# Segment sums by running sums and border terms by two products, in a graph network on one core

### What does this kernel compute?

```python
m = concat([h[src], w], axis=1)                      # first network, h = x
tmp = relu(m @ W1.T + b1)                            # one message per edge
h_N = segment_sum(tmp, dst, num_segments=N_NODES)
x = layernorm(h + relu(concat([h, h_N], axis=1) @ W2.T))

def conv(x, Wq, bq, Wk, bk, Wv, bv, Ws, bs):         # three layers of this
    logits = sum(q[dst] * k[src], axis=-1) / sqrt(d)
    alpha = softmax of logits over the edges of one dst
    return segment_sum(alpha[:, None] * v[src], dst) + x @ Ws + bs
out = layernorm(x + conv3(conv2(conv1(x))))
```

### What does the change do?

The message product is turned round: weights stationary, 512 edges as columns, so that messages lie with features on the partitions. VectorE then runs one scan per tile along the edges (`running_sums`: state = same * state + message, where `same` is 0 at a segment's first edge), with the state handed from tile to tile; the sums go to DRAM, tile by tile, in that layout. In the destination stage one backward scan per tile (`segment_sums`: state = max(same * state, sum)) stands in for the selection matrix, its products and the four carries; it runs after the means of its iteration. Two masks are written to DRAM at the start and read back per tile. In the layers, `ends` and `fixes` get rows for both chunks of a pair, so that one product of 258 columns does two chunks; four small loads per tile fill them, where there were two.

```diff
@@ PE, source stage
-                    for j in range(J):
-                        c = slice(j * P, (j + 1) * P)
-                        nc.tensor.matmul(bank[4][:, c], wt[:, k, c], w1b_s[:, :], start=j == 0, stop=False)
-                    for j in range(J):
-                        c = slice(j * P, (j + 1) * P)
-                        mm = nc.tensor.matmul(bank[4][:, c], seT[:, k, c], w1a_s[:, :], start=False, stop=j == J - 1)
-                    mm.then_inc(s_e[1], 1)
+                    nc.tensor.matmul(bank[4][:, :], w1b_s[:, :], wt[:, k, :], start=True, stop=False)
+                    nc.tensor.matmul(bank[4][:, :], w1a_s[:, :], seT[:, k, :], start=False, stop=True).then_inc(s_e[1], 1)
@@ ACT, source stage
-                        act.wait_ge(S_out[0][k], slot_count(0, t - 2, k, 2))
-                    nc.scalar.activation(mrow[:, k], chunk_rows(bank[4][:, :]), ACT.Relu).then_inc(s_a[1], 1)
+                        act.wait_ge(summed, count(0, t - 2))
+                    nc.scalar.activation(mT[:, k], bank[4][:, :], ACT.Relu).then_inc(s_a[1], 1)
@@ DVE
+            def running_sums(t):
...
+                dve.wait_ge(s_a[1], count(0, t))
+                dve.wait_ge(same_in[t % 4], slot_count(0, t, t % 4, 4))
...
+                nc.vector.tensor_tensor_scan(sumT[:, k], same[:, t % 4], mT[:, k], sumT[:, 1 - k, T - 1:T] if t else 0.0,
+                                             ALU.mult, ALU.add).then_inc(summed, 1)
+            def segment_sums(t):
...
+                dve.wait_ge(rows_in[t % 4], slot_count(0, t, t % 4, 4))
+                dve.wait_ge(seg_in[t % 4], slot_count(0, t, t % 4, 4))
...
+                nc.vector.tensor_tensor_scan(g1T[:, k, ::-1], same[:, t % 4, ::-1], rr[:, t % 4, ::-1], 0.0,
+                                             ALU.mult, ALU.max).then_inc(t_v[1], 1)
@@ DVE, end of an iteration of the source stage
                 if on(1):
                     chunk_index(i - 1)
+                if on(2):
+                    running_sums(i - 2)
@@ DVE, destination stage
-                    select(i, u % 2, seg[:, u % 4], t_v[0])
...
-                add_carry(0)
                 node_zy(dve, *node)
-                add_carry(1)
...
-                add_carry(2)
                 node_sums(dve, *node)
                 edge_sums(dve, 4, 1, i, u, on, chain, at, ey[:, u % 4])
-                add_carry(3)
...
                 edge_means(dve, 4, 1, i, u, on, chain, at)
+                if on(2):
+                    segment_sums(i - 2)
                 if on(4):
                     place_in_chunk(NT + i - 4)
@@ PE, destination stage
-                    for j in range(J):
-                        mm = nc.tensor.matmul(bank[4 + 2 * k][:, j * P:(j + 1) * P], rr[:, k4, j, :], sel[:, k, j, :],
-                                              start=True, stop=True)
-                    mm.then_inc(t_e[1], 1)
@@ GpSimd, destination stage
-                gp.wait_ge(t_v[1], (t - 1) * 4 + 1)
+                gp.wait_ge(t_v[1], count(0, t - 1))
                 rank_row(r, 0)
-                gp.wait_ge(t_v[1], (t - 1) * 4 + 3)
                 rank_row(r, 1)
@@ SP, layers
-                        sp.dma_start(ends[FIX:2 * FIX, k, :], tail_d[:, t * T:(t + 1) * T].broadcast_to([FIX, T])).then_inc(
-                            fix_in[k], 16)
-                        sp.dma_start(fixes[FIX:2 * FIX, k, :], fix_d[l][:, t * J * (D + 1):(t + 1) * J * (D + 1)]).then_inc(
-                            fix_in[k], 16)
+                        for m in range(2):
+                            sp.dma_start(ends[(m + 1) * FIX:(m + 2) * FIX, k], pair_part(tail_d[:, t * T:(t + 1) * T].broadcast_to(
+                                [FIX, T]), m)).then_inc(fix_in[k], 16)
+                            sp.dma_start(pair_part(fixes[(m + 1) * FIX:(m + 2) * FIX, k], m),
+                                         pair_part(fix_d[l][:, t * J * (D + 1):(t + 1) * J * (D + 1)], m)).then_inc(fix_in[k], 16)
@@ PE, layers
-                        for j in range(J):
-                            nc.tensor.matmul(ps[j // 2][:, j % 2, :], ends[:, k, j * P:(j + 1) * P],
-                                             fixes[:, k, j * (D + 1):(j + 1) * (D + 1)], start=j % 2 == 0, stop=False)
+                        for n in range(2):
+                            nc.tensor.matmul(bank[3 + n][:, 0:2 * (D + 1)], ends[:, k, n, :],
+                                             fixes[:, k, n * 2 * (D + 1):(n + 1) * 2 * (D + 1)], start=True, stop=False)
```

More of the change, by code:

```diff
@@ L133, in gnn_program @@
         U = [nc.dram_tensor(f"u{l}", (2 * NS, D), FP32).ap() for l in range(LAYERS)]
-        msg_d = nc.dram_tensor("msg_d", (NS, D), FP32).ap()
+        sums_d = nc.dram_tensor("sums_d", (NT, P, T), FP32).ap()
+        same_d = nc.dram_tensor("same_d", (2, NS), U8).ap()
         hs_d = nc.dram_tensor("hs_d", (NS, D), FP32).ap()
@@ L209, in gnn_program @@
         ey = phase("ey", [P, 4, J, D])
-        seg = phase("seg", [P, 4, J, 2, P], U8)
+        same = phase("same", [P, 4, T], U8)
         idx_all = phase("idx_all", [P, NC], I32)
@@ L223, in gnn_program @@
         shared.close()
-        ends = sb("ends", [ROWS, 2, T], BF16)
+        ends = sb("ends", [ROWS, 2, J // 2, P], BF16)
         fixes = sb("fixes", [ROWS, 2, J * (D + 1)], BF16)
@@ L251, in gnn_program @@
         ordb, firstb, tailb = phase("ordb", h, U8), phase("firstb", h, U8), phase("tailb", h, BF16)
+        sameb = phase("sameb", [HC, 2, 2, P], U8)
         attr_parts = phase("attr_parts", [P, 3, ATTRS * NS // P], BF16)
@@ L258, in gnn_program @@
         e1T = phase("e1T", [P, 2, T])
-        mrow = phase("mrow", [P, 2, J, D])
+        mT = phase("mT", [P, 2, T])
+        sumT = phase("sumT", [P, 2, T])
         r1, r2 = phase("r1", [P, 2, J, D]), phase("r2", [P, 2, J, D])
@@ L262, in gnn_program @@
         hT = sb("hT", [P, NS])
-        rr = hT[:, (NT - 6) * T:(NT - 2) * T].rearrange("p (a j f) -> p a j f", a=4, j=J)
+        rr = hT[:, (NT - 6) * T:(NT - 2) * T].rearrange("p (a n) -> p a n", a=4)
         eT = hT[:, (NT - 2) * T:].rearrange("p (a n) -> p a n", a=2)
@@ L657, in gnn_program @@
         s_lb, pool_biased = sem("s_lb"), sem("pool_biased")
+        summed, s_sameout = sem("summed"), sem("s_sameout")
+        same_in = [sem(f"same_in{k}") for k in range(4)]
         s_fin = [sem(f"s_fin{k}") for k in range(2)]
@@ L668, in seg_rows, with same_rows, pair_part @@
             return seg_d[bass.ds(t * J, J), :].rearrange("c e -> (c e)").unsqueeze(0).broadcast_to([P, J * 2 * P])
+        def same_rows(n, t):
+            return same_d[n:n + 1, bass.ds(t * T, T)].broadcast_to([P, T])
         def chunk_rows(v):
             return v.rearrange("p (j f) -> p j f", j=J)
+        def pair_part(rows, m):
+            return rows.rearrange("r (q m f) -> r q m f", q=J // 2, m=2)[:, :, m]
         def wait_all(eng, pairs):
@@ L680, in gnn_program @@
         src_end = ([(q[k], in_slot(2, k, 1)) for q in S_out for k in range(2)]
-                   + [(s_lanes, 176), (s_scout, 16), (s_segout, 48)])
+                   + [(s_lanes, 176), (s_scout, 16), (s_segout, 48), (s_sameout, 32)])
         dst_end = [(q[k], in_slot(2, k, 1)) for q in (e1_out,) for k in range(2)] + [(act_hT, NT)]
@@ L781, in gnn_program @@
         bias_raw = hT[0:SPLIT, (NT - 10) * T:(NT - 10) * T + NBIAS]
-        bias_rest = rr.rearrange("p a j e -> p (a j e)")[0:SPLIT, 0:NBIAS]
+        bias_rest = rr.rearrange("p a n -> p (a n)")[0:SPLIT, 0:NBIAS]
         bq_wide = x1[:, 0].rearrange("p j f -> p (j f)")[:, 0:LAYERS * SPLIT]
@@ L833, in src_step @@
                     sp.dma_start(bass.AP(table_d.tensor, P, [[P, HC], [HC * P, 2], [1, P]]), vd[:, :, :]).then_inc(s_table, 16)
+                    for n in range(2):
+                        sp.dma_start(bass.AP(same_d.tensor, n * NS, [[P, HC], [HC * P, 2], [1, P]]), sameb[:, n]).then_inc(s_sameout, 16)
                     for n, b in enumerate((ordb, firstb)):
@@ L861, in src_step @@
                             w_in[k], 16)
[L862 to L866, removed]
+                if on(0):
+                    t, k = i, u % 4
+                    if t == 0:
+                        sp.wait_ge(s_sameout, 32)
+                    if t >= 4:
+                        sp.wait_ge(summed, count(0, t - 4))
+                    sp.dma_start(same[:, k], same_rows(0, t)).then_inc(same_in[k], 16)
                 if on(3):
                     t, k = i - 3, (u - 3) % 2
+                    sp.wait_ge(summed, count(0, t))
+                    settle(sp)
+                    sp.dma_start(sums_d[t], sumT[:, k]).then_inc(S_out[0][k], 16)
                     sp.wait_ge(s_v[0], (i - 2) * 5 + 2)
@@ L888, in dst_step @@
                     t, k = i + 2, (u + 2) % 4
-                    if not isinstance(t, int) or t >= 4:
-                        sp.wait_ge(t_e[1], count(0, t - 4))
+                    if t >= 4:
+                        sp.wait_ge(t_v[1], count(0, t - 4))
```

(39 more changed lines are left out.)

### What did one profiled run look like?

The page is one execution under the profiler, slowest core; times in us unless marked ns, Lnnn a source line. Parts: engine busy times, 40 slices in busy tenths (PEclk is TensorE's granted clock), DMA queues, the critical chain, the costliest instruction groups (busy, mean ns, idle before and its releaser), DMA issues. The chain is left out here.

```text
span 2313.3 us, 52402 instructions
## 1 busy us (share of the span) xinstructions
PE 2071.7 (90%) x14246; PEld 1645.7 (71%) x14246; DVE 2027.9 (88%) x9892; ACT 1684.5 (73%) x3960; POOL 1379.7 (60%) x1415
## 2 busy tenths in 40 slices
PE   4899999999999999898989989989998988899881
PEld 4688888887878787676766667665676666777771
DVE  6899998989999999998888798877899988999993
ACT  2688888888888888866656766557776767788882
POOL 3677777741777777256773276771465652255576
PEclk8999999999999999999999999999999999999996
DMA  7887777765666666356977567886555555555561
GB/s 117 139 230 218 210 221 211 222 202 157 179 186 191 188 189 175 120 163 176 256 228 219 163 178 212 244 234 194 150 176 158 162 149 158 143 179 179 170 205 61
DMA packets 563730, 422.72 MB, mean 183 GB/s; under 512 B 82501, under 2 KB 490609, under 8 KB 563440
## 3 DMA queue, kind: packets, MB, share of 16 engines
q1 hardware_dynamic: 519103, 330.32, 49.9%
q0 software_dynamic: 43904, 88.44, 14.7%
q10 hardware_dynamic: 432, 0.60, 0.1%
HBM read 225.97 MB, written 194.74 MB: 182 GB/s over the span
## 5 line engine op out<-in xcount | busy, mean ns | idle before, releaser
L1011 POOL DMA_INDIRECT er<-u,slot_rows x588 | 567.9, 966 | 429.0 <-issue 302.6
L483 ACT ACTIVATE ob<-zb,fbias,ri 128x128 f32<-128x128 f32 x784 | 320.9, 484 | 2.8 <-DMA out_rows<-ob 2.8
L1120 POOL DMA_INDIRECT out_rows<-hT,logit_c x196 | 195.2, 996 | 174.4 <-issue 172.0
L1024 POOL DMA_INDIRECT found_rows<-table_d,chunk_i x196 | 185.4, 946 | 153.8 <-DVE chunk_i L1652 59.0
L1011 POOL DMA_INDIRECT er<-in_x,src_all x196 | 190.0, 969 | 102.6 <-issue 45.0
L577 DVE TENSOR_SCALAR x<-yb,mv,ri 128x128 f32<-128x128 f32 x784 | 236.3, 369 | 0.0
L763 DVE SCALAR_TENSOR_TENSOR g1T<-bseg,g1T,bank 128x128 f32<-128x128 uint8 x567 | 196.1, 346 | 43.2 <-PE bank L1368 19.9
L1011 POOL DMA_INDIRECT er<-in_x,dst_all x196 | 195.0, 995 | 63.8 <-issue 46.6
L449 ACT ACTIVATE xT<-bank 128x512 f32<-128x512 f32 x196 | 116.5, 595 | 144.5 <-PE bank L381 144.4
L397 PEld LDWEIGHTS bank<-ws_s,h2T 128*128 128x128 f32 x1568 | 206.2, 194 | 7.3
L410 PE MATMUL bank<-w2a_s,xT 128*128 128x128 f32 x1568 | 210.8, 278 | 0.3 <-DVE ri L558 0.3
(11 more groups left out here) (252 smaller groups left out, 5564.3 us busy)
## 6 DMA issues: line engine op xcount, KB each, us to landing
xr<-in_x SPq DMA_DIRECT2D x196, 256.0 KB
u<-e SPq DMA_DIRECT2D x196, 256.0 KB
out_rows<-ob SPq DMA_DIRECT2D x196, 256.0 KB
hs_d<-er SPq DMA_DIRECT2D x147, 256.0 KB
u<-r SPq DMA_DIRECT2D x98, 256.0 KB, 4.0
hr<-hs_d SPq DMA_DIRECT2D x98, 256.0 KB
bseg<-seg_d SPq DMA_DIRECT2D x147, 128.0 KB
msg_d<-mrow SPq DMA_DIRECT2D x49, 256.0 KB
```

Of the source, the lines that this page charges most:

```text
L483: op = nc.scalar.activation(ob[:, k, j, :], zb[:, u % 4, j, :], ACT.Identity, scale=ri[:, u % 4, 0, j:j + 1], bias=fbias[:, u % 4, j:j + 1])
L1011: gp.indirect_dma_start(er[:, t % 4, j, 0:D], None, rows, bass.IndirectOffsetOnAxis(ids[:, t * J + j:t * J + j + 1], 0)).then_inc(done[t % ...
L1024: gp.indirect_dma_start(found_rows[:, k, j, :], None, table_d, bass.IndirectOffsetOnAxis(chunk_i[:, PAIR * r + j:PAIR * r + j + 1], 0)).th ...
L1120: gp.indirect_dma_start(out, bass.IndirectOffsetOnAxis(scat_all[:, t * J + j:t * J + j + 1], 0), hT[:, t * T + j * P:t * T + (j + 1) * P], ...
```

### How fast was the old version?

| | |
|---|---|
| median of 3 runs | 2315.88 us (2313.34 to 2318.01) |
| profiled execution, its own time | 2315.11 us |
| its span | 2313.3 us |
| TensorE busy | 2071.7 us (90%) |
| VectorE busy | 2027.9 us (88%) |
| ScalarE busy | 1684.5 us (73%) |
| GpSimd busy | 1379.7 us (60%) |
| granted TensorE clock, mean | 0.972 |

### What was expected?

The prediction took VectorE to become the source stage's limit and GpSimd's gathers to bound the destination stage. Source +17, destination 0 and borders -10 on 2316 gave about 2323 us; it predicted 2322, range 2293 to 2350.

### Did it help?

The edit cost 4.3% of the run time.

The changed kernel takes 2415.88 us (2404.98 to 2417.14, 4 runs) against 2314.61 us (4 runs): a ratio of 1.043, 95% interval 1.041 to 1.045, so it is slower by 101 us. The forecast was 2322 us, 2293 to 2350.

The account below looks back on a forecast made before the run.

Parts of the forecast that it names:

- The destination stage, counted as nothing gained: Destination stage: GpSimd's gathers leave no room, relief of VectorE and TensorE brings at most some 10 us; counted as 0.
- The source stage: Source stage: VectorE, with a new scan of 1.1 us, becomes the limit at 9.1 us per tile; about 17 us more.
- The border products: Layers: paced by weight loads of 98 ns; two instead of four save up to some 20 us of TensorE, 10 counted.
- The forecast's own unpriced sentence: Destination stage: table gathers wait for a scan ending VectorE's iteration, destination rows queue behind and reach TensorE later; no size.
- Its best case: Whole kernel: scan takes 0.8 us and hides in VectorE's idle time, destination stage gains 10 us, borders 20: 2290 us.

### Why was the prediction wrong?

**The destination stage, counted as nothing gained, lost 66 us; this is the step that failed.** It is most of the 94 us between the forecast and the measured time. The forecast said that GpSimd's six gathers per tile leave no room for a gain, and the runs fit that: with the new waits loosened, the stage took 375.2 us against 376.8 before the change, although VectorE and TensorE have less to do. No run made the gathers cheaper, so that they set the pace there is read from the trace and not shown. It also said that the table gathers would wait for a scan at the very end of VectorE's iteration and the destination rows queue behind them, and then gave that no price. And it missed a second wait on the same scan: the SP queue's load of sums, which reuses a slot that the scan of the running iteration gives back, and which holds up the node stores issued behind it. The main cause of the measured outcome is this: in the destination stage both in-order queues, SP and GpSimd, were tied to the scan at the end of VectorE's iteration, where they had been tied to TensorE's products of the iteration before and to carries at its start and middle. With the load alone moved one iteration later the kernel took 2403.62 us, with the table gathers alone released earlier 2412.23, with both 2349.94, against 2415.88 as changed.

**The source stage was seen rightly and sized too small.** The forecast had VectorE become the limit, for the scan over 512 messages that it now runs per tile, and the stage 17 us longer; it was 34.9. The scan over 512 elements took 1.27 us, not 1.1. VectorE's own work per tile before the change was 349.10 us in 380 for 43 tiles, 8.1 us, and not 7.8: tiles had been counted as GpSimd records divided by six, and GpSimd also adds a bias for most node tiles (33 of its 281 records there). 8.1 and 1.27 make 9.4, against 8.9 per step before (428.6 us over 48 steps): with these sizes the forecast's own working would have given an estimated 22 us. The stage took 463.5 us, 9.7 per step. The forecast also left out that ScalarE's message buffer now comes free only after the scan: with the scan moved to the start of the iteration the stage took 452.8 us in the one trace taken, and with the scan, and so the sums, left out 435.3.

**The border products, two wide ones per tile in the layers instead of four, were credited with 10 us and gave none.** The forecast took them to be paced by their weight loads, 98 ns each. Half the loads went, but a product of 258 columns took twice as long as one of 129: 58.6 us busy for 294 against 60.1 for 588, 199 and 102 ns each. (Two loads of 98 ns on 147 tiles would also have been 28.8 us, where the forecast said some 20.) TensorE's busy time in the layers fell from 866.2 to 857.3 us in 954, 7.8 us of it in the logits' products right behind; the layers' length went from 951.1 to 952.8. TensorE was at 91% there before the change and yet not what a tile waited for: after it, ScalarE waited 146 us for the value products, whose weight loads waited 57 us for VectorE's carries. The term came from an engine's busy time, with no wait to show that this engine sets the pace.

**The range** added up small shifts of work, ±28 us, and had no room for a stage whose order of work breaks. The forecast's own unpriced sentence was where the room was wanted: VectorE's iteration is some 8 us long, and a queue released at its end instead of its start or middle can lose part of that in every iteration in which nothing else covers it; the 66.2 us are 1.4 us in each of 48. Its best case, by its own terms, was 2286 us and not 2290; beside the 66 us that matters little.

The Trainium skill, page Perfetto Trace Analysis, section Optimization Strategy, says that a kernel can have several regimes whose most-contended engine changes over time, and tells the reader to look, within one regime, for the semaphore behind a gap. The traces agree: before the change TensorE was full in the source stage (220.00 of 220 us), and GpSimd's gathers with the gaps before them filled the destination stage (200.8 us in the 200 from 700 to 900). After the change no engine was full in the destination stage, and the lists of waits named the two suspects that the runs then confirmed.

### What carries over to other kernels?

When one long operation takes the place of several short ones, list everyone who waited on the short ones, in-order DMA queues and ring slots included, and ask at what point of the iteration each is released now; then move the loads and gathers, or the operation, so that each waits for an event that comes early enough for everything queued behind, such as that of the iteration before (moving the scan itself within the destination stage's iteration was not tried). The time that a queue stands is not itself the cost: with both waits loosened the SP queue still stood 219.9 us for scans from 606 to 980 us, where it had stood 282.3. If two waits hang on the same event, lifting one can show almost nothing (12 us here, and 4 us within the spread) while both are worth 66, so a small effect of a single edit does not clear a suspect. Count relief only on the engine that a trace shows as the one waited for.

### What was not expected of the hardware?

A scan on VectorE is dear per element: 425 ns over 128 and 1274 ns over 512, which is 2.2 ns per further element. Between a carry over 128 (328 ns) and the selection over 512 (679 ns) it is 0.9 ns. The operations of each pair differ in operands and types, so both figures are estimates.

In the destination stage TensorE's granted clock fell with its load. Before the change it was 1.00, with TensorE busy 352.94 us of 376; after it 0.92, with 349.55 of 443, and with both waits loosened still 0.94, with 322.12 of 360: most of the time at the level of 2.4 GHz, with stretches at 1.2 GHz between. From 708.0 to 710.4 us of the kernel after, TensorE was busy for 0.45 us; the granted clock was 1.00 up to 711.6 us, 0.66 and 0.59 on average from 711.6 to 713 and from 713 to 716, and 1.00 again from 716 to 721.6. Eight products with `h2T` took 1.49 us in the slow stretch, and eight of the next node tile 1.05 behind it:

```profile
711.59 1.49 PE L400 MATMUL bank<-ws_s,h2T 128*128 128x128 f32 x8
...
721.60 1.05 PE L400 MATMUL bank<-ws_s,h2T 128*128 128x128 f32 x8
```

TensorE was busy nearly as long as before, although its selection products (51.7 us) were gone; how much of that the clock explains was not taken apart. The lower clock by itself does not make the stage 66 us longer: with both waits loosened it was 0.94, still under the 1.00 of before, and the stage took 375.2 us.

A tiny VectorE operation over 4 elements takes 0.15 us alone. From 100 to 480 us of the kernel after, it took 0.97 to 1.80 us in the 24 of 32 cases in which GpSimd's bias add ran beside it (timeline):

```profile
305.78 1.45 DVE L516 SCALAR_TENSOR_TENSOR fbias<-mv,ri 128x4 f32<-128x4 f32 x1
305.92 1.28 POOL L1080 TENSOR_TENSOR x<-x,last_bias 128x512 f32<-128x512 f32 x1
```

They end within 0.03 us of each other, though by these records VectorE's began first. The Trainium skill, page SBUF — State Buffer, section SBUF: two separate sides, states that VectorE and GpSimd share a pair of SBUF ports under an exclusive lock, so that a VectorE operation with two SBUF inputs and a GpSimd operation that reads SBUF exclude each other; the trace agrees. In the same stretch before the change it was 17 of 35 cases, with 0.95 to 1.47 us. After the change, where VectorE is the limit of the source stage, such a case lengthens its work by about a microsecond.
